# Inverse row sums of attention by DMA through DRAM instead of through TensorE, and the projection weights' load two steps later

## The chip, the cores and the metric

One core of a Trainium2 chip runs the whole program. The metric is the device time of one execution in microseconds (us). Before the change it was 2995.99 us, the median of three runs (2994.96, 2995.99 and 3002.38).

## The reference, cut to what matters

A layer of a language model on 2048 tokens of width 512: an embedding with a low-rank addition, an attention block with 16 heads of width 128, and a mixture of experts. The change lies in the attention:

```python
scores = jnp.einsum('bqhd,bkhd->bhqk', q, k) / ATTN_SCALE
scores = jnp.where(causal[None, None], scores, jnp.zeros((), dtype=scores.dtype))
max_v = jnp.max(jnp.abs(scores), axis=-1, keepdims=True)
sgn = jnp.sign(scores)
attn_w = sgn * jnp.exp(sgn * scores - max_v)
attn = attn_w / (jnp.sum(jnp.abs(attn_w), axis=-1, keepdims=True) + 1e-06)
z = jnp.einsum('bkhd,bhqk->bqhd', v, attn)
out = jnp.einsum('bqhd,hdm->bqm', z, W_O) + b_O
```

The division by the row sums can be made after the product with v: z of a query is its unnormalised sum times the inverse of that query's row sum. It is this inverse that the change carries on another way.

## The kernel before, in words

The program has four phases, one after the other: embedding, attention, output projection with routing, experts. All that the change touches is in `attention_phase`.

The attention runs 16 heads, and in each head 16 steps, one for each tile of 128 queries. The tiles go in four groups of four; `GROUPS = [0, 1, 3, 2]` says that a head works through the tiles 0 to 3, 4 to 7, 12 to 15 and 8 to 11. A tile with index i has i + 1 blocks of 128 keys, so the first steps of a head are short and the later ones long. The first head is written out, the next fourteen are a hardware loop of two heads each, and the last is written out with some further steps behind it, in which the pipeline runs empty.

Every engine has its own instruction stream, written step by step, and waits on semaphores. In step i of a head:

- PE makes the scores of tile i (`scores`), turns the weights of the tile three steps back (`turn`, f32 transposes into `p_turn`), multiplies the tile four steps back with v (`values`, into `p_z`), and in between makes the next head's projections (`project`, into the one bank `p_proj`, in steps 6 to 15 and 0 and 1);
- ACT takes the absolute value and the sign of the scores (`abs_and_sign`), the exponential of the tile one step back, the upper half of the turned weights (`high_halves`, `wt_hi`), and splits a piece of the expert weights (`piece_high`), which have nothing to do with the attention;
- DVE reads the projections (`read_projection`), makes the lower halves (`low_halves`, `wt_lo`), sums the tile two steps back (`sum_up`), and finds the maximum of tile i;
- POOL adds the rotary parts, multiplies the exponential by the sign (`put_sign`), and makes the lower halves of projections, z and expert pieces;
- SP issues the DMAs: in every step it waits until POOL is done with the expert piece of the step before, stores that piece, and loads the piece for the next step. In step 2 it also loads the q, k and v weights of the head after next into `w_in` (768 KB) and its `bv`; for that it first waits until DVE has split the weights that lie there (`w_low`, also in step 2).

The inverse sums of a group of four tiles go this way, with g the number of the group in its head, and steps over 15 in the next head:

- step 4g+5, DVE, `inverses`: adds 1e-6 to the four sums (`total_eps`), takes the reciprocal (`inv_total`, 128 partitions by 4 tiles), and multiplies the identity by each of the four columns (`diag`, 128 by 512);
- step 4g+6, PE, `row_of_inverses`: a product of ones with `diag` in f32, so that every partition has the row of 512 inverses, in the bank of `p_z` that is free;
- step 4g+7, ACT, `copy_inverses`: copies the row to `inv_row`;
- step 4g+8, `read_z`: DVE multiplies `p_z` by `inv_row` into z, ACT (`z_high`) and POOL (`z_low`) split it in halves, and SP stores them.

So `diag` comes in steps 5, 9, 13 and 1, the product in steps 6, 10, 14 and 2, the copy in steps 7, 11, 15 and 3, and z in steps 8, 12, 0 and 4. In its step each engine does these in a fixed place: DVE reads z ahead of its first `wt_lo`, and makes `diag` behind the sum; PE makes the product behind the values of the step, ahead of the projections; ACT copies at the start of its step, and splits z just ahead of the expert piece.

Of the kernel before, what the change touches and what calls it, by code (L numbers as in the profile page):

```python
# [10 lines left out]
P = 128  # L11
# [10 lines left out]
NT = T // P  # L22
# [275 lines left out]
def attention_phase(nc, d, x_hi, x_lo, early):  # L298
# [6 lines left out]
    with ExitStack() as ctx:  # L305
# [4 lines left out]
        ones = sb("ones", [P, P])  # L310
# [15 lines left out]
        diag = sb("diag", [P, 4, P])  # L326
        inv_row = sb("inv_row", [P, 512])
# [11 lines left out]
        consts_set = sem("b_consts_set")  # L339
# [23 lines left out]
        diag_done = sem("diag_done")  # L363
        inv_row_done = sem("inv_row_done")
        inv_row_copied = sem("inv_row_copied")
# [25 lines left out]
        WO_AT = 4  # L391
        SPLIT_AT = FILL + NPB - NT
        WARM = H // 2 - 1

        def heads(eng, step):
# [7 lines left out]
            for i in range(NT + LAG + 2):  # L403
                step(H - 1, (H - 1) % 2, i, False)
# [31 lines left out]
        def _(sp):  # L436
# [28 lines left out]

            load_piece(0, 0)
            load_piece(0, 1)

            def step(h, parity, i, prev):
# [15 lines left out]
                if i == 2 and prev is not False:  # L485

                    load(h + 2, parity)
                got = group_at(h, i, LAG + 2, prev)
                if got:
# [3 lines left out]
                    sp.dma_start(d["z"][GROUPS[g]][:, rows, :], z_half[:, :, :]).then_inc(z_out, 16)  # L493

# [7 lines left out]
        def _(pe):  # L502
            pe.wait_ge(consts_set, 1)

# [52 lines left out]
            def row_of_inverses(h, g):  # L557

                pe.wait_ge(diag_done, 4 * h + g + 1)
                wait(pe, z_read, 4 * h + g)  # L560
                pe.matmul(p_z[(g + 1) % 2][:, :], ones[:, :], diag[:, :, :].rearrange("p j n -> p (j n)"), start=True,
                          stop=True).then_inc(inv_row_done, 1)

            def values(h, parity, p, quarter):
# [4 lines left out]
                if quarter == 0:  # L569
                    if p % 4 == 0:  # L570
                        wait(pe, z_read, 4 * h + q - 1)
                        wait(pe, inv_row_copied, 4 * h + q)
# [14 lines left out]
            def step(h, parity, i, prev):  # L587
# [14 lines left out]
                if got := group_at(h, i, LAG, prev):  # L602
                    row_of_inverses(got[0], got[2])
# [12 lines left out]
        def _(v):  # L616
            v.memset(ones[:, :], 1.0).then_inc(consts_set, 1)
            v.tensor_scalar(bqk[:, :, :], bqk[:, :, :], WS, None, ALU.mult).then_inc(bias_scaled, 1)
            v.wait_ge(bias_scaled, 1)
            v.wait_ge(consts_set, 1)  # L620
# [68 lines left out]
            def inverses(h, g):  # L689
# [4 lines left out]
                v.wait_ge(eps_added, m + 1)  # L694
                v.reciprocal(inv_total[:, :], total_eps[:, :]).then_inc(inv_done, 1)
                v.wait_ge(inv_done, m + 1)
                wait(v, inv_row_done, m)
                v.scalar_tensor_tensor(diag[:, :, :],
                                       ident[:, :].rearrange("p (a n) -> p a n", a=1).to_broadcast([P, 4, P]), ZS / PS,
                                       inv_total[:, :].rearrange("p (j a) -> p j a", a=1).to_broadcast([P, 4, P]),  # L700
                                       ALU.mult, ALU.mult).then_inc(diag_done, 1)
# [13 lines left out]
            def read_z(h, g):  # L715
                m = 4 * h + g
                v.wait_ge(pv_done, m + 1)
                v.wait_ge(inv_row_copied, m + 1)
                wait(v, z_split, m)
                v.tensor_tensor(z[:, :], p_z[g % 2][:, :], inv_row[:, :], ALU.mult).then_inc(z_read, 1)  # L720
# [5 lines left out]
            def step(h, parity, i, prev):  # L726
# [4 lines left out]
                if got := group_at(h, i, LAG + 2, prev):  # L731
                    read_z(got[0], got[2])
# [24 lines left out]
        def _(act):  # L757
# [49 lines left out]
            def copy_inverses(h, g):  # L807
                m = 4 * h + g
                act.wait_ge(inv_row_done, m + 1)
                wait(act, z_read, m)  # L810
                act.activation(inv_row[:, :], p_z[(g + 1) % 2][:, :], ACT.Copy).then_inc(inv_row_copied, 1)

# [21 lines left out]
            def step(h, parity, i, prev):  # L834
                behind = lagged(h, i, LAG, prev)
                if got := group_at(h, i, LAG + 1, prev):
                    copy_inverses(got[0], got[2])
# [20 lines left out]
                if got := group_at(h, i, LAG + 2, prev):  # L858
                    z_high(got[0], got[2])
# [10 lines left out]
        def _(pool):  # L870
# [52 lines left out]
            def step(h, parity, i, prev):  # L923
# [7 lines left out]
                if got := group_at(h, i, LAG + 2, prev):  # L931
# [768 lines left out]
```

## Time and profile before

| | |
|---|---|
| median of three runs | 2995.99 us |
| the profiled execution | 2984.55 us |
| its span, first to last instruction | 2982.6 us |
| mean granted TensorE clock | 0.941 of 2.4 GHz |
| busy PE, DVE, ACT, POOL | 87%, 75%, 62%, 64% of the span |

The span is that of one execution taken by the profiler; what lies around it is 1.95 us. Busy shares are means over four phases with different limits, so they say little of the attention by itself; the phase lies from about 100 to 2022 us. In the rows below, a line is one group of instructions or one instruction: its place in the kernel (L698), the engine, the operation, what it writes and reads, its shape. In a timeline the first two numbers are its start and its length in us, and the brackets tell how long the engine stood idle ahead of it and who ended that. SPq is SP's queue of DMA issues; there the length is that of the issue, not of the transfer.

### The profile page before, as it was taken

How to read it: one execution, taken by the hardware profiler on the slowest of the kernel's cores; microseconds unless marked ns; L12 is line 12 of the kernel's file. 1: busy time of each engine (PE TensorE's matmuls, PEld its weight loads, DVE VectorE, ACT ScalarE, POOL GpSimd, SP SyncE). 2: the span in 40 equal slices, each digit the busy share in tenths (PEclk: the TensorE clock that was granted, in tenths of full speed). 3: DMA queues.
4: the chain of work that ended last, by engine and by line, in shares of the span. 5: the costliest groups of instructions: out<-in, count | busy, mean ns of one | idle time of the engine just before them, and what ended most of it. 6: DMA issues, size and time to landing. Idle time of an engine off the chain costs nothing. (4 is left out here: it accounts for less than half of the span.)

```text
span 2982.6 us, 71193 instructions
## 1 busy us (share of the span) xinstructions
PE 2585.7 (87%) x23968; PEld 1774.1 (59%) x23968; DVE 2223.9 (75%) x4318; ACT 1850.2 (62%) x3747; POOL 1901.3 (64%) x1944
## 2 busy tenths in 40 slices
PE   7688988988898888889898898877997999999993
PEld 2356666656566566566565665653444666777772
DVE  6388988988989888889899898884775444444553
ACT  1187887887877878778778778780002444444542
POOL 5377776777777777777777787661112665666662
PEclk9889999999999999999999999888998999999997
DMA  5032122121221221221212212224414888888888
GB/s 165 31 109 82 48 72 69 51 74 46 71 75 47 68 72 49 72 68 52 73 58 61 73 44 68 80 80 178 174 48 146 198 204 186 210 185 184 191 190 237
DMA packets 188154, 312.44 MB, mean 105 GB/s; under 512 B 18560, under 2 KB 119808, under 8 KB 181312
## 3 DMA queue, kind: packets, MB, share of 16 engines
q1 hardware_dynamic: 149344, 214.31, 22.1%
q0 software_dynamic: 37632, 91.25, 15.6%
q8 instruction: 155, 2.54, 0.4%
q10 hardware_dynamic: 864, 3.03, 0.3%
q14 instruction: 159, 1.30, 0.1%
HBM read 357.28 MB, written 122.70 MB: 161 GB/s over the span
## 5 line engine op out<-in xcount | busy, mean ns | idle before, releaser
L907 POOL TENSOR_TENSOR a<-a,sign 128x512 f32<-128x512 f32 (+3 forms) x640 | 661.2, 1058 | 256.3 <-ACT a L792 240.5
L711 DVE SCALAR_TENSOR_TENSOR wt_lo<-p_turn,wt_hi 128x512 f16<-128x512 f32 (+3 forms) x640 | 372.0, 604 | 147.2 <-ACT wt_hi L803 144.1
L786 ACT ACTIVATE a<-p_score 128x512 f32<-128x512 f32 (+3 forms) x640 | 360.6, 563 | 125.5 <-PE p_score L538 124.7
L553 PE MATMUL p_turn<-ident_a,a 128*128 128x128 f32 x2176 | 352.5, 281 | 76.7 <-DVE wt_lo L711 65.5
L579 PE MATMUL p_z<-wt_hi,v_hi 128*128 128x128 f16 x2176 | 400.0, 224 | 18.3 <-DVE wt_lo L711 18.1
L579 PE MATMUL p_z<-wt_lo,v_hi 128*128 128x128 f16 x2176 | 400.3, 224 | 0.0
L579 PE MATMUL p_z<-wt_hi,v_lo 128*128 128x128 f16 x2176 | 399.9, 224 | 0.0
L803 ACT ACTIVATE wt_hi<-p_turn 128x512 f16<-128x512 f32 (+3 forms) x640 | 355.3, 576 | 63.7 <-PE p_turn L553 63.3
L553 PEld LDWEIGHTS p_turn<-ident_a,a 128*128 128x128 f32 x2176 | 262.7, 144 | 211.6 <-issue 109.6
L1449 POOL DMA_INDIRECT scratch_sum<-y,tok_at x160 | 253.8, 1586 | 209.6 <-ACT y L1518 106.9
L1479 PE MATMUL p_up<-xd_hi,wd 128*128 128x128 f16 x3840 | 345.1, 221 | 37.0 <-DVE xd_lo L1554 20.6
L787 ACT ACTIVATE sign<-p_score 128x512 bf16<-128x512 f32 (+3 forms) x640 | 364.9, 570 | 0.0
L1479 PE MATMUL p_up<-xd_lo,wd 128*128 128x128 f16 x1920 | 335.8, 221 | 0.0
L1479 PEld LDWEIGHTS p_up<-xd_hi,wd 128*128 128x128 f16 x3840 | 303.8, 99 | 44.8 <-issue 23.6
L686 DVE TENSOR_REDUCE total<-a 128x1 f32<-128x128 f32 (+15 forms) x256 | 326.4, 1275 | 0.3 <-POOL a L907 0.3
L792 ACT ACTIVATE a<-a,bias 128x128 f32<-128x128 f32 (+15 forms) x256 | 317.9, 1242 | 5.8 <-DVE bias L680 5.8
L882 POOL TENSOR_TENSOR by_cos<-by_cos,by_sin 128x512 f32<-128x512 f32 x128 | 162.5, 1270 | 200.3 <-DVE by_sin L651 200.3
L538 PE MATMUL p_score<-k_hi,q_hi 128*128 128x512 f16 (+3 forms) x640 | 229.0, 358 | 59.9 <-ACT sign L787 47.5
L515 PE MATMUL p_proj<-x_hi,w_hi 128*128 128x512 f16 x512 | 212.9, 416 | 62.2 <-DVE by_sin L651 56.3
L579 PEld LDWEIGHTS p_z<-wt_hi,v_hi 128*128 128x128 f16 x2176 | 219.1, 101 | 42.9 <-issue 38.2
L916 POOL TENSOR_TENSOR we<-we_in,we 128x320 f16<-128x320 f32 x256 | 205.3, 802 | 45.0 <-ACT we_in L828 44.9
L538 PE MATMUL p_score<-k_hi,q_lo 128*128 128x512 f16 (+3 forms) x640 | 229.8, 359 | 0.0
(184 smaller groups left out, 6854.1 us busy)
## 6 DMA issues: line engine op xcount, KB each, us to landing
wd<-scratch_wsplit SPq DMA_DIRECT2D x160, 1280.0 KB
we_in<-in_wexp SPq DMA_DIRECT2D x256, 160.0 KB, 2.5
scratch_wsplit<-we SPq DMA_DIRECT2D x256, 160.0 KB, 2.2
scratch_z<-z_half SPq DMA_DIRECT2D x64, 256.0 KB, 2.0
zs<-scratch_z SPq DMA_DIRECT2D x16, 1024.0 KB, 10.8
w_in<-in_wqkv SPq DMA_DIRECT2D x16, 768.0 KB, 4.2
sum<-scratch_sum SPq DMA_DIRECT2D x8, 1024.0 KB, 10.0
scratch_sum<-in_zero SPq DMA_DIRECT2D x18, 256.0 KB, 4.8
```

What stands on the lines that cost most here:

```text
L538: last = pe.matmul(p_score[s][:, 0:m], qx[parity][:, i * P:(i + 1) * P], kx[parity][:, c0:c0 + m], start=(x == 0), stop=(x == 2))
L553: last = pe.transpose(p_turn[s][:, j * P:(j + 1) * P], a[i % 4][:, (b + j) * P:(b + j + 1) * P], ident[:, :])
L579: last = pe.matmul(p_z[q % 2][:, cols], vx[parity][:, b, :], wx[p % 2][:, b, :], start=(b == 0 and x == 0), stop=(b == i and x == 2))
L686: v.tensor_reduce(total[:, i % 4:i % 4 + 1], a[i % 4][:, 0:P * (i + 1)], AX.X, ALU.add, apply_absolute_value=True).then_inc(total_done, 1)
L711: v.scalar_tensor_tensor(wt_lo[p % 2][:, b:b + m, :], p_turn[(bank_no(p) + n) % 2][:, 0:m * P].rearrange("p (j n) -> p j n", j=m), PS, wt_ ...
L786: act.activation(a[i % 4][:, c0:c0 + w], p_score[s][:, 0:w], ACT.Abs, scale=SCORE).then_inc(abs_done, 1)
L787: act.activation(sign[i % 4][:, c0:c0 + w], p_score[s][:, 0:w], ACT.Sign).then_inc(sign_done, 1)
L792: act.activation(a[i % 4][:, 0:P * (i + 1)], a[i % 4][:, 0:P * (i + 1)], ACT.Exp, bias=bias[:, i % 4:i % 4 + 1]).then_inc(exp_done, 1)
L803: act.activation(wt_hi[p % 2][:, b:b + m, :], p_turn[(bank_no(p) + n) % 2][:, 0:m * P].rearrange("p (j n) -> p j n", j=m), ACT.Copy, scale ...
L907: pool.tensor_tensor(a[i % 4][:, cols], a[i % 4][:, cols], sign[i % 4][:, cols], ALU.mult).then_inc(signed_done, 1)
L1449: pool.indirect_dma_start(d[f"sum{a}"], at, y[n % G][:, :], None, compute_op=ALU.add).then_inc(added[a], 16)
L1479: last = pe.matmul(p_up[u % 2][:, m * P:(m + 1) * P], we[u][:, half, w], x[u % 2][:, c, :], start=(c == 0 and p == 0), stop=(c == DC - 1 a ...
```

## The change

- `diag`, `row_of_inverses` with its `ones`, and `copy_inverses` go, with their semaphores.
- In step 4g+6 SP writes `inv_total` to a small DRAM buffer (`inverses_out`), one contiguous 16 bytes of each partition, so that the four inverses of a partition lie side by side: 128 x 4 becomes one row of 512. In step 4g+7 SP waits for that DMA and reads the row back, broadcast to 128 partitions (`inverses_in`), into one of two `inv_row` tiles.
- `read_z` and all that follows it (`z_high`, `z_low`, the store) move from step 4g+8 to 4g+9. It is now a scalar_tensor_tensor that also applies the constant ZS / PS, and reads the row with a step of four elements, since token n of tile j lies at 4n + j.
- DVE waits ahead of the reciprocal until the DMA of the group before has read `inv_total`.
- SP loads the weights of the head after next in step 4 instead of step 2.
- The last head has one step more.

```diff
-        diag = sb("diag", [P, 4, P])
-        inv_row = sb("inv_row", [P, 512])
+        inv_row = [sb(f"inv_row{i}", [P, 512]) for i in range(2)]
...
+        LOAD_AT = 4
...
-            for i in range(NT + LAG + 2):
+            for i in range(NT + LAG + 3):
                 step(H - 1, (H - 1) % 2, i, False)
...
+            def inverses_out(h, g):
+                sp.wait_ge(inv_done, 4 * h + g + 1)
+                sp.dma_start(d["inv"][g % 2:g % 2 + 1, :].rearrange("a (p j) -> (a p) j", p=P), inv_total[:, :]).then_inc(
+                    inv_out, 16)
+
+            def inverses_in(h, g):
+                sp.wait_ge(inv_out, 16 * (4 * h + g + 1))
+                sp.dma_start(inv_row[g % 2][:, :], d["inv"][g % 2:g % 2 + 1, :].to_broadcast([P, 512])).then_inc(
+                    inv_row_in[g % 2], 16)
...
-                if i == 2 and prev is not False:
-
+                if i == LOAD_AT and prev is not False:
                     load(h + 2, parity)
-                got = group_at(h, i, LAG + 2, prev)
+                got = group_at(h, i, LAG + 3, prev)
...
+                if got := group_at(h, i, 3, prev):
+                    inverses_out(got[0], got[2])
+                if got := group_at(h, i, 4, prev):
+                    inverses_in(got[0], got[2])
...
-            def row_of_inverses(h, g):
-
-                pe.wait_ge(diag_done, 4 * h + g + 1)
-                wait(pe, z_read, 4 * h + g)
-                pe.matmul(p_z[(g + 1) % 2][:, :], ones[:, :], diag[:, :, :].rearrange("p j n -> p (j n)"), start=True,
-                          stop=True).then_inc(inv_row_done, 1)
...
+                wait(v, inv_out, 16 * m)
                 v.reciprocal(inv_total[:, :], total_eps[:, :]).then_inc(inv_done, 1)
-                v.wait_ge(inv_done, m + 1)
-                wait(v, inv_row_done, m)
-                v.scalar_tensor_tensor(diag[:, :, :],
-                                       ident[:, :].rearrange("p (a n) -> p a n", a=1).to_broadcast([P, 4, P]), ZS / PS,
-                                       inv_total[:, :].rearrange("p (j a) -> p j a", a=1).to_broadcast([P, 4, P]),
-                                       ALU.mult, ALU.mult).then_inc(diag_done, 1)
...
-                v.wait_ge(inv_row_copied, m + 1)
+                v.wait_ge(inv_row_in[g % 2], 16 * (2 * h + g // 2 + 1))
                 wait(v, z_split, m)
-                v.tensor_tensor(z[:, :], p_z[g % 2][:, :], inv_row[:, :], ALU.mult).then_inc(z_read, 1)
+                by_tile = lambda row: row[:, :].rearrange("p (j n) -> p j n", n=P)
+                v.scalar_tensor_tensor(by_tile(z), by_tile(p_z[g % 2]), ZS / PS,
+                                       inv_row[g % 2][:, :].rearrange("p (n j) -> p j n", n=P), ALU.mult,
+                                       ALU.mult).then_inc(z_read, 1)
...
-            def copy_inverses(h, g):
-                m = 4 * h + g
-                act.wait_ge(inv_row_done, m + 1)
-                wait(act, z_read, m)
-                act.activation(inv_row[:, :], p_z[(g + 1) % 2][:, :], ACT.Copy).then_inc(inv_row_copied, 1)
```

## Rows read from the trace of the kernel before

**Rows 1.** Windows: stretch, length, busy PE, PEld, DVE, ACT, POOL, clock, DMA.
```profile
165.00:2022.00 1857.00, 1629.67 (x15014) 1140.98 (x15014) 1637.43 (x2351) 1482.12 (x2990) 1382.38 (x1502) 0.94 0.22 65
...
641.56:699.83 58.27, 53.05 (x472) 36.01 (x470) 55.83 (x75) 51.50 (x101) 48.92 (x51) 0.97 0.17 50
...
632.50:639.30 6.80, 5.52 (x18) 2.42 (x19) 6.26 (x10) 6.51 (x15) 4.36 (x6) 0.50 0.26 75
```

**Rows 2.** One tile's instructions (diag, z): ns min/median/max, first and last start.
```profile
L698 DVE SCALAR_TENSOR_TENSOR diag<-ident_a,inv_total x64: 691/1391/1411, 164.4 to 2010.6; 128x512 f32<-128x512 f32 x64
...
L720 DVE TENSOR_TENSOR z<-p_z,inv_row x64: 676/682/693, 181.7 to 2018.9; 128x512 f32<-128x512 f32 x64
```

**Rows 3.** Timeline of DVE, steps 1 to 7 of one head.
```profile
615.79 0.78 DVE L698 SCALAR_TENSOR_TENSOR diag<-ident_a,inv_total 128x512 f32<-128x512 f32 x1
616.49 0.54 DVE L711 SCALAR_TENSOR_TENSOR wt_lo<-p_turn,wt_hi 128x384 f16<-128x384 f32 x1
...
621.16 0.69 DVE L711 SCALAR_TENSOR_TENSOR wt_lo<-p_turn,wt_hi 128x512 f16<-128x512 f32 x1 [0.99 <-ACT wt_hi L803]
...
623.25 1.76 DVE L624 SCALAR_TENSOR_TENSOR w_lo<-w_in,w_hi 128x1536 f16<-128x1536 f32 x1 [0.61 <-ACT w_hi L761]
...
632.90 0.56 DVE L711 SCALAR_TENSOR_TENSOR wt_lo<-p_turn,wt_hi 128x384 f16<-128x384 f32 x1 [2.41 <-ACT wt_hi L803]
...
634.50 1.41 DVE L698 SCALAR_TENSOR_TENSOR diag<-ident_a,inv_total 128x512 f32<-128x512 f32 x1
635.83 0.51 DVE L672 TENSOR_TENSOR a<-a,mask 128x128 f32<-128x128 f32 x1
...
641.56 0.75 DVE L647 SCALAR_TENSOR_TENSOR by_cos<-p_proj,bqk,cos 128x512 f32<-128x512 f32 x1 [0.76 <-PE p_proj L515]
```

**Rows 4.** Timeline of PE, step 2 of the same head.
```profile
618.99 1.08 PE L561 MATMUL p_z<-diag,ones 128*128 128x512 f32 x2
619.90 0.60 PE L553 MATMUL p_turn<-ident_a,a 128*128 128x128 f32 x4
```

**Rows 5.** Timeline of ACT, steps 3 and 4 of the same head.
```profile
623.12 0.59 ACT L811 ACTIVATE inv_row<-p_z 128x512 f32<-128x512 f32 x1
623.60 0.60 ACT L786 ACTIVATE a<-p_score 128x512 f32<-128x512 f32 x1
...
628.08 0.70 ACT L817 ACTIVATE z_half<-z 128x512 f16<-128x512 f32 x1
630.69 0.47 ACT L827 ACTIVATE we<-we_in 128x320 f16<-128x320 f32 x1 [1.92 <-DMA we_in<-in_wexp]
```

**Rows 6.** Timeline of SP's issues, then who waited, in total, times, longest.
```profile
625.19 0.33 SPq L440 DMA_DIRECT2D w_in<-in_wqkv  x1
...
627.02 0.47 SPq L453 DMA_DIRECT2D we_in<-in_wexp  x1
...
ACT we L827 <- DMA we_in<-in_wexp: 43.1, 21, 4.4
```

**Rows 7.** Timeline of PE, steps 5 and 6 of the same head.
```profile
632.54 0.50 PE L538 MATMUL p_score<-k_hi,q_hi 128*128 128x384 f16 x1 [2.35 <-ACT sign L787]
...
635.96 2.08 PE L561 MATMUL p_z<-diag,ones 128*128 128x512 f32 x2 [1.24 <-DVE diag L698]
```

**Rows 8.** Timelines of DVE and PE, steps 13 and 14 of the head before.
```profile
580.57 1.39 DVE L698 SCALAR_TENSOR_TENSOR diag<-ident_a,inv_total 128x512 f32<-128x512 f32 x1
...
583.83 0.63 PE L553 MATMUL p_turn<-ident_a,a 128*128 128x128 f32 x4 [2.19 <-DVE wt_lo L711]
...
588.85 1.02 PE L561 MATMUL p_z<-diag,ones 128*128 128x512 f32 x2
```

**Rows 9.** DMA issues by line: KB each, median us from issue to landing.
```profile
we_in<-in_wexp SPq DMA_DIRECT2D x256, 160.0 KB, 2.5
...
scratch_z<-z_half SPq DMA_DIRECT2D x64, 256.0 KB, 2.0
...
bo<-in_bo SPq DMA_DIRECT2D x1, 256.0 KB, 3.4
```

More of the change, by code:

```diff
@@ L309, in attention_phase @@
         mask16 = sb("mask16", [P, P], BF16)
-        ones = sb("ones", [P, P])
         by_cos = [sb(f"by_cos{i}", [P, 512]) for i in range(2)]
@@ L337, in attention_phase @@
         p_z = [ps(f"p_z{i}", [P, 512]) for i in range(2)]
-        consts_set = sem("b_consts_set")
         mask_done = sem("mask_done")
@@ L362, in attention_phase @@
         inv_done = sem("inv_done")
-        diag_done = sem("diag_done")
-        inv_row_done = sem("inv_row_done")
-        inv_row_copied = sem("inv_row_copied")
+        inv_out = sem("inv_out")
+        inv_row_in = [sem(f"inv_row_in{i}") for i in range(2)]
         wt_turned = sem("wt_turned")
@@ L502, in _ @@
         def _(pe):
-            pe.wait_ge(consts_set, 1)
             def project(h, parity, k, quarters):
@@ L571, in values @@
                         wait(pe, z_read, 4 * h + q - 1)
-                        wait(pe, inv_row_copied, 4 * h + q)
                     pe.wait_ge(proj_split, NPB * h + 3 * (i // 4) + 3)
@@ L601, in step @@
                 score(2)
-                if got := group_at(h, i, LAG, prev):
-                    row_of_inverses(got[0], got[2])
                 fill((0,))
@@ L616, in _ @@
         def _(v):
-            v.memset(ones[:, :], 1.0).then_inc(consts_set, 1)
             v.tensor_scalar(bqk[:, :, :], bqk[:, :, :], WS, None, ALU.mult).then_inc(bias_scaled, 1)
             v.wait_ge(bias_scaled, 1)
-            v.wait_ge(consts_set, 1)
             def w_low(n):
@@ L730, in step @@
                     read_projection(got[0], (parity + got[1]) % 2, got[2])
-                if got := group_at(h, i, LAG + 2, prev):
+                if got := group_at(h, i, LAG + 3, prev):
                     read_z(got[0], got[2])
@@ L835, in step @@
                 behind = lagged(h, i, LAG, prev)
-                if got := group_at(h, i, LAG + 1, prev):
-                    copy_inverses(got[0], got[2])
                 if i < NT:
@@ L857, in step @@
                     high_halves(behind[0], behind[2], (3,))
-                if got := group_at(h, i, LAG + 2, prev):
+                if got := group_at(h, i, LAG + 3, prev):
                     z_high(got[0], got[2])
@@ L930, in step @@
                     proj_low(filler[0], (parity + filler[1]) % 2, filler[2])
-                if got := group_at(h, i, LAG + 2, prev):
+                if got := group_at(h, i, LAG + 3, prev):
                     z_low(got[0], got[2])
@@ L1692 @@
     d["z"] = nc.dram_tensor("scratch_z", [NB, P, 2 * H, 512], F16).ap()
+    d["inv"] = nc.dram_tensor("scratch_inv", [2, 512], F32).ap()
     d["rows"] = nc.dram_tensor("scratch_rows", [T + P, ROW], F32).ap()
```

## The prediction

> **What bounds the kernel now.** I read the busy times by stretch first, then the waits that ended longest, then the timelines of one head, engine by engine. The attention phase takes 1857 of 2982.6 us, with PE and DVE each busy for 88% of it and the TensorE clock granted at 0.94 on average [rows 1]: no engine is idle enough to be ignored, and the bound changes with the step. Sixteen heads of sixteen steps run nearly alike, some 116 us each, so I work through one head (SP issues its w_in load at 625.19 us) and multiply. The reader should see three regimes. From step 7 to step 13 DVE runs almost without a gap (55.8 of 58.3 us) [rows 1], so what DVE loses there is time. From step 13 to 15 DVE waits for ACT, ACT for PE's transposes, and PE itself starts when DVE's wt_lo comes (2.19 us idle) and then runs on [rows 8]. From step 1 to 5 the path leaves DVE for PE, then ACT: DVE idles 0.99, 0.61 and 2.41 us for ACT [rows 3], and ACT idles 1.92 us for a DMA [rows 5].
>
> That DMA wait is SP's doing. In step 2 SP stands at the w_in load until DVE's w_lo (623.25 + 1.76 us) is done; only then, at 625.19, does it issue 768 KB, and the expert piece that ACT wants in step 4 goes out at 627.02, behind it [rows 3, 6]. ACT gets it at 630.69. The piece takes 3.6 us where the median is 2.5. Over the kernel ACT waits 43.1 us in 21 places for such pieces [rows 6].
>
> **The inverse row before.** Per group of four tiles: DVE's diag (median 1391 ns, 691 at best), two f32 matmuls of PE (1.08 us the pair, 2.08 at half clock) and an ACT copy (0.59) [rows 2, 4, 5, 7]. All three go. Costs are taken from start to start, so that overlap isn't counted twice.
>
> **Steps 1 to 5.** On the path from DVE's wt_lo of step 1 to its wt_lo of step 5 (616.49 to 632.90):
> - diag of step 1, 616.49 - 615.79 = 0.70 us [rows 3];
> - the inverse matmuls of step 2, which stand ahead of the transpose that ACT waits for: 619.90 - 618.99 = 0.91 [rows 4];
> - ACT's copy in step 3: 623.60 - 623.12 = 0.48 [rows 5];
> - ACT's z_high moves from step 4 to behind step 5's transposes: about 0.6 (0.70 less overlap) [rows 5];
> - the wait for the piece: 1.92 [rows 5]. SP passes step 2 without standing, and the piece of step 4 goes out without 768 KB ahead of it.
>
> Together 4.61 us on ACT, less what z costs more in step 1 (below, 0.35): 4.26. DVE caps that. Its work ahead of 632.90 ends at 632.90 - 2.41 = 630.49; without its two smaller waits (1.60), diag (0.70) and step 4's z (0.6), and with 0.35 more in step 1, it would end at 627.94. Then the moved z of step 5 comes (0.96 start to start), so wt_lo starts at 628.9: **4.0 us gained.**
>
> **Steps 5 to 7.** Diag of step 5 goes: 635.83 - 634.50 = 1.33. DVE's 0.76 us wait for the projection goes too, since PE loses the 1.24 us wait for diag and the 2.08 us of matmuls ahead of that projection [rows 3, 7]: **2.1 us.** PE is late there also because its clock was at half (0.50, the 1.2 GHz level) from 632.5 to 639.3, after the 2.35 us in which it waited for ACT's sign [rows 1, 7].
>
> **Steps 7 to 13.** DVE-bound. Two diags go (1.39 long as in step 5, so 1.33 from start to start), and z moves from steps 8 and 12 to 9 and 13, as many as before: 2 x (1.33 - 0.35) = **2.0 us.** PE can follow, since it idled 2.19 us before step 13's transpose [rows 8].
>
> **Steps 13 to 15.** PE-bound; the inverse matmuls of step 14 (1.02 long) give back about **0.9 us** [rows 8].
>
> **What is added.** *The strided z.* The old z takes 682 ns median [rows 2]; a scalar_tensor_tensor of the same 512 columns with one operand in PSUM, all contiguous, takes 0.69 us (wt_lo at 621.16) [rows 3], so the third factor is free. No row of this trace shows a DVE read with a step of four words. The lower bound is 0.69 us. A gain is excluded, since columns and operands are the same. As the upper bound I take 1.39, the one 512-column row that runs at half pace [rows 2], though there the cause may be another: that one reads both operands from SBUF, beside POOL. z is nearer to its own row by operands but not by stride; I take the middle, 1.04, so 0.35 more.
> The Trainium skill (Vector Engine (DVE) Microarchitecture Reference, section 5.2, "The SBUF access granule: adjacent pairs") speaks against this read: a port keeps its rate only on runs of two or more adjacent words, and single-word hops cost 1.73 to 2.50 ns per column instead of 1.05. By its figures, with its 75 ns per instruction, z would be an estimated 0.96 to 1.36 us, and the forecast below would become 2882 to 2900. No row of the kernel before shows it.
>
> *The two DMAs.* SP issues inv_out in step 6 of a group, inv_in in step 7, and z reads in step 9. A 256 KB store lands in 2.0 us, and a row broadcast to 128 partitions, as inv_in is, in 3.4 beside other loads [rows 9]. The 16-byte rows of inv_out aren't shown; between 2.0 and 3.4 again, as I have no reason for less. The tightest round is the one over steps 2, 3 and 5, the short steps: the diags of steps 1 and 5 start 18.7 us apart, 4.7 us a step, so from SP's step 2 to DVE's step 5 are 14 us, less the 4.0 gained: 10 against 4 to 7. Hidden, at nothing; without that cover the excess falls on DVE in step 5, once a head. SP waits for inv_done and inv_out with the next step's piece behind it, but both were signalled a step before. DVE's new wait for inv_out ahead of its reciprocal stands on a DMA of the group before, several steps old.
>
> *The moved load.* In step 4 nothing holds it, as w_lo was done in step 2. It goes behind the load of piece 5 and ahead of that of piece 6, which ACT wants at the end of step 6, a step of 4.7 us after its issue; behind 768 KB it takes 3.6. Hidden with about 1 us to spare.
>
> *What moves with z.* ACT's z_high is counted above for step 5; in steps 1, 9 and 13 it stands behind the transposes that DVE waits for. POOL's z_low goes into steps 1, 5, 9 and 13, where POOL has waits of its own; without them the next tile's signs would come later by its length. SP's store of z goes one step later too, behind that step's piece; only the z_high of the next group, four steps on, waits for it. bv's load moves with w_in's. The last head has one step more, which holds only its last z; that waits for PE's last values as before. I set all of this at nothing.
>
> **The sum.** 4.0 + 2.1 + 2.0 + 0.9 = 9.0 us per head. At four of these places a second engine follows within half a microsecond (DVE behind ACT in step 5, ACT behind DVE in step 6, PE behind DVE in steps 9 and 13), so part will turn into new waits; I keep five sixths, 7.5 us (a choice, not a row). Fourteen middle heads give 105; the first and the last have only part of the terms, 6 together. The profiled execution took 2984.55 us (span 2982.6): 2984.6 - 111 = 2873.6. The median of the runs shown, 2995.99, lies 11.4 above it: **2885 us.**
>
> **The rivals.**
> 1. *Only DVE's work counts.* Its idle time of steps 2 to 5 stays because PE's or ACT's chain turns out the limit there. For it: PE idles little between 616 and 630. Against it: ACT's 1.92 us wait has a plain cause. Left are the diags, 0.70 + 3 x 1.33 - 4 x 0.35 = 3.3 us per head, 49 in all with the ends: 2947 us. Chance 0.20.
> 2. *The stall moves, and doesn't go.* Piece 6 comes as late behind the load in step 6 as piece 4 did: ACT waits 1.92 us there, of which 5/6 x 14 heads = 22 us come back: 2907 us. Against it: the 1 us of slack above. Chance 0.14. That the change doesn't do what it says is this case: the wait would only have another step.
> 3. *Slower: the clock.* PE loses 64 pairs of matmuls, and its clock is at half where it has just waited 2.35 us [rows 1, 7]. The mean of 0.94 over 1857 us is some 14 us at half per head. Were PE to stand longer for DVE, the low stretches could grow over the PE-bound steps 13 to 15. Each further microsecond at half costs half a microsecond, so it decides from 15 us more per head (2 x 7.5); at 20 more, (10 - 7.5) x 14 = 35 us slower: 3031 us. Against it: the change shortens the waits that went ahead of the low stretches. Chance 0.05.
>
> **How the numbers follow.** Forecast 0.58, rivals 0.20, 0.14 and 0.05; 0.03 is left for an outcome near no change. Below, z at its lower bound (4 x 0.35) and no loss to new waits give 10.4 us per head, 152 in all, 2844 us; above, the range takes in rival 1: 2844 to 2950. What a measurement of this kernel can tell from no change is about 0.3%, 9 us. Faster by over 0.3%: 0.92; within it 0.03; slower 0.05.
>
> **What would show it.** Right: L827's wait for we_in near zero in the middle heads; DVE's idle of 2.41 us in step 5 under 0.5; no half-rate stretch after step 4; z between 0.69 and 1.39 us, with no wait for the row; heads near 109 us. Wrong: a wait of z for its DMA, z above 1.4 us, ACT waiting for a piece in step 6, or a lower mean clock. The forecast fails most easily in the five sixths, and in steps 1 to 5, where three engines hand over.

## The result, and the profile after

The changed kernel takes **2843.05 us** (median of four runs, 2840.17 to 2846.0) against 2995.47 for the kernel before beside it: ratio 0.949, interval 0.9475 to 0.9508. The forecast was 2885, in a range of 2844 to 2950, so the time lies just under the lower end. The profiled execution took 2844.72 us (span 2842.8), the one of before 2984.55: from profile to profile the gain is 139.8 us where 111 were forecast.

The busy times by stretch, of the kernel after: first the attention phase, then the four stretches of the prediction for one head (the fifth head of sixteen, as in [rows 1]); columns as there.

```profile
165.00:1880.00 1715.00, 1501.37 (x14885) 1091.09 (x14883) 1578.96 (x2287) 1450.59 (x2927) 1355.31 (x1502) 0.99 0.28 81
579.47:592.29 12.82, 11.39 (x122) 8.45 (x121) 11.28 (x21) 12.10 (x28) 9.15 (x13) 1.00 0.45 128
592.29:598.91 6.62, 6.10 (x47) 3.56 (x44) 6.03 (x12) 6.62 (x16) 5.16 (x7) 1.00 0.63 224
598.91:654.36 55.45, 48.57 (x447) 33.46 (x448) 53.73 (x74) 50.08 (x99) 49.02 (x54) 1.00 0.21 60
654.36:673.56 19.20, 17.01 (x196) 13.42 (x197) 15.50 (x25) 13.90 (x27) 12.71 (x14) 1.00 0.23 67
```

Both windows of the attention phase end 3 us behind the start of the last z: 1857 us before, 1715 now, and the granted clock rose from 0.94 to 0.99 [rows 1]. In the four stretches of the head the clock is at its upper level, 2.4 GHz; before, the stretch 632.50 to 639.30 stood at 0.50, the lower level, 1.2 GHz [rows 1]. Over the 14 middle heads PE spent 12.2 us per head at the lower level before, and 1.2 now.

A head runs from DVE's third wt_lo of step 1 to the same of the next head. I cut it at the events that the prediction used and took the mean over the 14 middle heads, each from start times in the timelines. The last column is the prediction's raw sum, before it kept five sixths:

| stretch | its end | before | after | gain | forecast |
|---|---|---|---|---|---|
| steps 1 to 5 | DVE's wt_lo of step 5 (632.90, 592.29) | 16.63 | 12.79 | 3.84 | 4.0 |
| 5 to 7 | DVE's first by_cos (641.56, 598.91) | 9.06 | 6.61 | 2.45 | 2.1 |
| 7 to 13 | PE's transposes at 699.83, 654.36 | 58.13 | 55.56 | 2.57 | 2.0 |
| 13 to 15 | PE's transposes two tiles on | 19.10 | 18.10 | 1.00 | 0.9 |
| to step 1 | DVE's third wt_lo | 14.10 | 14.29 | -0.19 | 0 |
| head | | 117.02 | 107.35 | 9.67 | 9.0 |

The prediction's 4.0 holds diag and z of step 1, which lie ahead of the third wt_lo and so in the last stretch of the head before; the account at the end puts them there.

The new operations, in the answers on the tile z (count, then ns minimum/median/maximum), on the waits (total, times, longest) and on the DMA issues (KB, median us from issue to landing), kernel after:

```profile
L716 DVE SCALAR_TENSOR_TENSOR z<-p_z,inv_row x64: 1049/1079/1114, 185.3 to 1877.0; 128x512 f32<-128x512 f32 x64
...
DVE z L716 <- DMA inv_row<-scratch_inv: 1.4, 3, 1.0
...
DVE wt_lo L706 <- ACT wt_hi L801: 63.1, 84, 4.2
...
ACT we L819 <- DMA we_in<-in_wexp: 14.0, 10, 3.2
...
inv_row<-scratch_inv SPq DMA_DIRECT2D x64, 256.0 KB, 3.4
...
scratch_inv<-inv_total SPq DMA_DIRECT2D x64, 2.0 KB, 2.8
```

z went from 0.682 [rows 2] to 1.079 us, and it hardly waits for its row (1.4 us in the whole kernel). ACT's wait for pieces fell from 43.1 us in 21 places [rows 6] to 14.0 in 10; the 31.3 us of it that lay in step 4 of the heads became 0.3. The row is in time by little, though. SP's issues in steps 2 to 4 and DVE's z of step 5, same head, kernel after:

```profile
582.62 0.38 SPq L467 DMA_DIRECT2D scratch_inv<-inv_total  x1
...
587.79 0.36 SPq L474 DMA_DIRECT2D inv_row<-scratch_inv  x1
...
590.66 0.33 SPq L438 DMA_DIRECT2D w_in<-in_wqkv  x1
...
591.22 1.09 DVE L716 SCALAR_TENSOR_TENSOR z<-p_z,inv_row 128x512 f32<-128x512 f32 x1
```

By the landing times of the two issues the row arrives at 591.14, 8.52 us after the first issue, and z starts 0.08 us later. Over the 14 middle heads it starts 0.08 to 1.35 us behind the landing (median 0.65), and in two of them it had to wait, 0.2 and 0.3 us. Where z plainly waits for the row, in the experiments, it also starts 0.08 us behind the landing, so 0.08 is no margin.

### The profile page after: what moved, and what is told of

Read it like the earlier page. It is cut to its first block and busy times, and to the rows that moved or that the text cites. A ratio compares the mean times of both kernels' runs of the same rounds, so it can differ in the third digit from the quotient of the medians.

```text
span 2842.8 us, 70790 instructions
## 1 busy us (share of the span) xinstructions
PE 2456.0 (86%) x23840; PEld 1723.1 (61%) x23840; DVE 2164.9 (76%) x4253; ACT 1818.6 (64%) x3683; POOL 1874.2 (66%) x1944
## 5 line engine op out<-in xcount | busy, mean ns | idle before, releaser
L897 POOL TENSOR_TENSOR a<-a,sign 128x512 f32<-128x512 f32 (+3 forms) x640 | 640.5, 1027 | 226.7 <-ACT a L790 209.5
L565 PE MATMUL p_turn<-ident_a,a 128*128 128x128 f32 x2176 | 346.6, 278 | 76.9 <-DVE wt_lo L706 65.4
L583 PE MATMUL p_z<-wt_hi,v_hi 128*128 128x128 f16 x2176 | 392.5, 222 | 18.2 <-DVE wt_lo L706 18.2
L583 PE MATMUL p_z<-wt_hi,v_lo 128*128 128x128 f16 x2176 | 392.7, 222 | 0.0
L583 PE MATMUL p_z<-wt_lo,v_hi 128*128 128x128 f16 x2176 | 392.7, 222 | 0.0
L790 ACT ACTIVATE a<-a,bias 128x128 f32<-128x128 f32 (+15 forms) x256 | 323.9, 1265 | 1.3 <-DVE bias L680 1.3
L527 PE MATMUL p_proj<-x_hi,w_hi 128*128 128x512 f16 x512 | 199.9, 390 | 89.2 <-DVE by_sin L651 85.0
L550 PE MATMUL p_score<-k_lo,q_hi 128*128 128x512 f16 (+3 forms) x640 | 223.9, 350 | 0.0
L550 PE MATMUL p_score<-k_hi,q_lo 128*128 128x512 f16 (+3 forms) x640 | 223.8, 350 | 0.0
```

Source lines behind the costliest of these rows:

```text
L550: last = pe.matmul(p_score[s][:, 0:m], qx[parity][:, i * P:(i + 1) * P], kx[parity][:, c0:c0 + m], start=(x == 0), stop=(x == 2))
L565: last = pe.transpose(p_turn[s][:, j * P:(j + 1) * P], a[i % 4][:, (b + j) * P:(b + j + 1) * P], ident[:, :])
L583: last = pe.matmul(p_z[q % 2][:, cols], vx[parity][:, b, :], wx[p % 2][:, b, :], start=(b == 0 and x == 0), stop=(b == i and x == 2))
L790: act.activation(a[i % 4][:, 0:P * (i + 1)], a[i % 4][:, 0:P * (i + 1)], ACT.Exp, bias=bias[:, i % 4:i % 4 + 1]).then_inc(exp_done, 1)
L897: pool.tensor_tensor(a[i % 4][:, cols], a[i % 4][:, cols], sign[i % 4][:, cols], ALU.mult).then_inc(signed_done, 1)
```

## The experiments

Theory: the raw sum of the single steps is right, and the new arrangement opens no new wait. Rivals: DVE's work alone counts; the gain is one of the clock; the parts hide one another. The kernels are the kernel before or after with one edit.

**The load alone.** The kernel before, with the load of w_in in the fifth step:

```diff
-                if i == 2 and prev is not False:
+                if i == 4 and prev is not False:
                     load(h + 2, parity)
```

> The kernel before with one edit: the load of w_in in step 4 instead of 2. Theory (the terms of the sum add up undiscounted, and the clock rises where PE's long waits go): ACT's 1.92 us wait in step 4 goes, DVE's 0.76 us wait behind the projection goes with the half-rate stretch behind it, 2.7 us per head, 14 heads: about 38 us faster than before, 2957 us; ACT waits for pieces some 12 us in all instead of 43. Rival (the stall only moves): ACT waits as long in step 6, no change, 2995 us. Rival (only DVE's own work counts): no change, 2995 us.

Measured: 2937.78 us, ratio 0.9818 (0.9789 to 0.9847), a gain of 56 us where 38 were expected. A middle head takes 113.78 us, 3.24 less where 2.7 were expected: 2.24 in steps 1 to 5, 1.02 in 5 to 7. The 14 middle heads make 45 us of it. Who waited for pieces, as in [rows 6], this kernel:

```profile
ACT we L826 <- DMA we_in<-in_wexp: 13.1, 8, 4.6
```

The load's share in steps 1 to 5 is the 1.92 us wait of [rows 5] and a little more. It doesn't come back in step 6, which was the second rival of the prediction: in the middle heads ACT waits there once, for 0.3 us.

**The load back.** The kernel after, with the load in the third step again:

```diff
-        LOAD_AT = 4
+        LOAD_AT = 2
```

> The changed kernel with the load of w_in back in step 2. Theory: ACT's wait in step 4 is back, 1.9 us per head or somewhat more, and PE's half-rate stretch behind it, 27 to 38 us: 2870 to 2881 us. Rival (with diag and the inverse product gone, the stall has cover): 2843 us as the changed kernel. Rival (the load is most of the gain): above 2920 us.

Measured: 2925.59 us, ratio 0.9776 (0.9743 to 0.9809): 82 us lost where 27 to 38 were expected. Steps 1 to 5 take 18.39 us (after: 12.79), more than before the change. SP, ACT and DVE in steps 2 to 5 of the fifth head, this kernel:

```profile
604.26 0.33 SPq L438 DMA_DIRECT2D w_in<-in_wqkv  x1
...
605.22 0.37 SPq L467 DMA_DIRECT2D scratch_inv<-inv_total  x1
...
606.57 0.47 SPq L451 DMA_DIRECT2D we_in<-in_wexp  x1
...
609.96 0.33 SPq L474 DMA_DIRECT2D inv_row<-scratch_inv  x1
```

```profile
611.09 0.47 ACT L819 ACTIVATE we<-we_in 128x320 f16<-128x320 f32 x1 [4.25 <-DMA we_in<-in_wexp]
...
612.78 0.49 ACT L801 ACTIVATE wt_hi<-p_turn 128x384 f16<-128x384 f32 x1
```

```profile
613.45 1.07 DVE L716 SCALAR_TENSOR_TENSOR z<-p_z,inv_row 128x512 f32<-128x512 f32 x1 [5.58 <-DMA inv_row<-scratch_inv]
614.44 0.55 DVE L706 SCALAR_TENSOR_TENSOR wt_lo<-p_turn,wt_hi 128x384 f16<-128x384 f32 x1
```

I had expected ACT's old wait for the piece, and it is there, longer. What I had not seen is the other queue effect: SP stands at the load until w_lo is done, so the 2 KB of inverses go out behind it and behind its 768 KB. They land 4.72 us after their issue (2.05 in the kernel after), the row is asked for only then, and z waits 5.58 us. Most of that is SP's standing: the first issue comes 8.79 us into the head, against 3.15 in the kernel after, while from there to the row's landing pass 8.15 us, against 8.52. The slow landing takes the time that the wait for SP's next step takes in the kernel after. Both waits end close together (wt_hi is ready at 613.27, z starts at 613.45), so each covers most of the other. The two halves of the change thus aren't independent: with the old load the row comes too late for z. The load gives 56 us alone, everything else 70 (2995.5 - 2925.6), and both 152. What is over, 26 us, arises in steps 1 to 5, and other stretches give part of it back: there the rest of the change gains 1.60 us per head behind the early load (14.39 to 12.79) and loses 1.76 behind the old one (16.63 to 18.39). What each of the two waits has of that, no run separates.

**The later z alone.** The kernel before, with z and all that follows it one step later (one of four such places; the last head gets its further step):

```diff
-                if got := group_at(h, i, LAG + 2, prev):
+                if got := group_at(h, i, LAG + 3, prev):
```

> The kernel before with one edit: z read, split and stored one step later; diag, product and copy stay. Theory: in step 4 ACT's time without z_high only lengthens its wait for the piece, since that is set by the DMA; no change, 2990 to 2998 us. Rival (moving z is a gain by itself, 0.6 us in step 4 and POOL's 1.2 us ahead of the rotary sum in steps 0, 8 and 12): 15 to 40 us faster, 2955 to 2980 us.

Measured: 2987.74 us, ratio 0.9981 (0.996 to 1.0002): no difference clear of the noise, as expected. Moving z is no part of the gain by itself. The sum hides a shift, though: per head, steps 7 to 15 gain 2.09 us (part of it by the clock: 8.3 us at half rate instead of 12.2), and steps 5 to 7 and the last stretch lose 0.38 and 1.57.

**DVE's diag back.** The kernel after, and behind each reciprocal DVE computes diag again, which nobody reads:

```diff
                 v.reciprocal(inv_total[:, :], total_eps[:, :]).then_inc(inv_done, 1)
+                v.wait_ge(inv_done, m + 1)
+                v.scalar_tensor_tensor(diag[:, :, :], ...).then_inc(diag_done, 1)
```

> The changed kernel with DVE's diag back in its place, read by no one. Theory: 0.70 + 3 x 1.33 = 4.7 us per head come back on DVE, 65 to 70 us: 2908 to 2913 us; if PE's waits behind DVE in steps 9 and 13 bring the half-rate stretches back, more, up to 2930. Rival (DVE has slack once the rest is gone): under 30 us, below 2873 us.

Measured: 2927.83 us, ratio 0.9779 (0.975 to 0.9809), 85 us lost; 5.1 per middle head, some 71 of the 85: 0.0 in steps 1 to 5, 0.4 in 5 to 7, 3.6 in 7 to 13, -0.4 in 13 to 15 and 1.5 behind them, where diag of step 1 stands. Two heads' steps 7 to 13, this kernel (first and second middle head, columns as above):

```profile
285.48:343.83 58.35, 49.80 (x447) 34.08 (x448) 55.68 (x76) 50.55 (x99) 50.45 (x53) 0.97 0.22 58
396.34:456.37 60.03, 51.48 (x447) 34.48 (x448) 55.76 (x76) 50.54 (x99) 50.45 (x53) 0.94 0.21 56
```

The heads alternate between these two. Against 55.46 in most heads of the kernel after, the better one loses 2.89. Its two diags take 2.25 from start to start; the clock, at 0.97 there against 1.00, leaves the rest open. The other head loses 1.68 more, with the clock at 0.94. So DVE's work is the larger part, in steps 7 to 13 and at step 1; and what it makes PE wait costs again by the clock.

**PE's product back.** The kernel after, with an f32 product of the old size in PE's old place, which nobody reads:

```diff
                 score(2)
+                if got := group_at(h, i, LAG, prev):
+                    row_of_inverses(got[0], got[2])
                 fill((0,))
```

> The changed kernel with an f32 product of the same shape back on PE at the old place, behind the reciprocal, read by no one. Theory (PE's product lay on the path in steps 2 and 14 alone, 0.9 us each): 1.8 us per head, 25 us: 2868 us; PE's other two products hide behind DVE. Rival (PE hides all four): 2843 us. Rival (PE is the bound everywhere): 4 x 0.9 us, 50 us and more: above 2893 us.

Measured: 2853.75 us, ratio 0.9521 (0.9486 to 0.9555). Per middle head only 0.4 us: 0.59 in steps 1 to 5, 0.0 up to step 13, 0.2 in 13 to 15, the rest given back. All five times lie above all four of the kernel after, by 10.7 us in the medians where 25 were expected; the ratios' intervals overlap, and the middle heads hold 6 of the 10.7.

**The row read in order.** The kernel after, with z reading inv_row without the step of four words (z is then scaled by the inverses of other queries):

```diff
-                                       inv_row[g % 2][:, :].rearrange("p (n j) -> p j n", n=P), ALU.mult,
+                                       by_tile(inv_row[g % 2]), ALU.mult,
```

> The changed kernel with z reading the row's first 512 words in order instead of with a step of four, so each query of z is scaled by another's inverse sum; nothing else differs. Theory (the step costs the difference between 1080 and 682 ns, and DVE is the bound where z stands): z takes 0.69 us; 4 x 0.4 = 1.6 us per head, 22 us less: 2821 us. Rival (the strided read is hidden in DVE's waits): 2843 us.

Measured: 2850.84 us, ratio 0.9516 (0.9483 to 0.955): no gain where 22 us were expected, though z takes 0.692 us. Steps 7 to 13 of the first middle head took 56.73 us in this kernel, against 55.46 in most heads of the kernel after, and the clock there points to the reason:

```profile
275.23:331.96 56.73, 50.26 (x447) 33.92 (x448) 53.42 (x74) 50.05 (x99) 48.62 (x53) 0.97 0.23 59
```

Stretches at half rate come back behind PE's wait for DVE's by_sin in step 7, 2.9 us per head on average (1.2 in the kernel after, 12.2 in the one before). Whether this is what eats the gain, and what such stretches cost elsewhere, is asked by the four kernels that follow.

**PE kept busy in its waits.** Products of 128x512 in f16 that nobody reads, placed where PE stands, into a PSUM bank that is free there. In the kernel with the load back, 14 of them:

```diff
+            def keep_busy(parity, bank, times):
+                for n in range(times):
+                    pe.matmul(bank[:, :], q_hi[parity][:, 0:P], k_hi[parity][:, 0:512], start=True, stop=True)
...
                 flip(0)
+                if i == 6 and prev is not False:
+                    pe.wait_ge(proj_read, NPB * h + NPB)
+                    keep_busy(parity, p_proj, 14)
                 score(1)
```

> The kernel after with the load back in step 2 (2925.6 us), and 14 more f16 products of 128x512 on PE in step 6 of its order, ahead of the scores at which PE stood 4.17 us for ACT's sign; they are written to p_proj, which is free then, and nobody reads them. At 0.22 us each they take 3.0 us of those 4.17, so the wait for the piece (61.7 us over 14 heads) stays. Theory (a good part of what the load in step 2 costs is the half-rate stretch that follows PE's wait): the 7.3 us at half rate per head fall under 2, and the time falls by up to half of the difference, 2.6 us x 14 = 37: 2888 to 2910 us. Rival (the clock's stretches are hidden by the wait for the piece anyway): the stretches go, but the time stays at 2920 to 2930. Second rival: PE's extra work is itself in the way, over 2930.

Measured: 2923.47 us, ratio 0.9762 (0.9733 to 0.9791). PE in the fifth head, this kernel:

```profile
612.13 3.19 PE L590 MATMUL p_proj<-k_hi,q_hi 128*128 128x512 f16 x14
616.28 0.34 PE L550 MATMUL p_score<-k_hi,q_hi 128*128 128x384 f16 x1 [0.97 <-ACT sign L792]
```

The same wait in the kernel with the load back and without the products:

```profile
612.95 0.48 PE L550 MATMUL p_score<-k_hi,q_hi 128*128 128x384 f16 x1 [4.17 <-ACT sign L785]
```

PE's wait of 4.17 us becomes 0.97, half-rate time falls from 7.5 to 4.4 us per middle head, and the time stays: 113.4 us per head, against 112.8. z still waits for its row there, 81.0 us in 14 places. So the half-rate time that went, in steps 1 to 7, had cost nothing there; what remains as the load's price is the two DMA waits.

In the kernel with the row read in order, 8 products, and the same in the kernel after:

```diff
                 score(2)
+                if i == 7:
+                    wait(pe, z_read, 4 * h)
+                    keep_busy(parity, p_z[1], 8)
                 fill((0,))
```

> The kernel after with z reading its row in order (so that z is scaled by other queries' inverses; 2850.8 us), and 8 more f16 products of 128x512 on PE in step 7, ahead of the projection for which it stood 3.21 us for DVE's by_sin, written to the p_z bank that is free then; nobody reads them. 8 x 0.22 = 1.8 us, less than that wait. Theory (the 4 x 0.35 us that the contiguous read saves on DVE were given back by 2.9 us per head at half rate after this wait): the stretches of step 7 go, and the time falls below the kernel after, to 2822 to 2835 us. Rival (what DVE saves turns into PE's wait, whatever the clock): 2843 to 2855, with or without stretches.

> The kernel after with the same 8 products on PE in step 7, where it stood 2.51 us for DVE's by_sin: what they cost or give there. The kernel after has 1.2 us per head at half rate left, so both theories expect little: 2835 to 2846 us. If the products are in PE's way: 8 x 0.22 x 14 = 25 us at most, 2868.

Measured: 2835.7 us, ratio 0.948 (0.9456 to 0.9503), and 2845.29, ratio 0.9506 (0.9483 to 0.953). The same steps 7 to 13 of the first middle head, row read in order, with the products:

```profile
271.58:326.60 55.02, 50.15 (x456) 33.99 (x454) 53.40 (x74) 50.01 (x99) 48.59 (x53) 1.00 0.23 61
```

1.71 us less than without them, on the same work of DVE (53.40 and 53.42 us busy), with the clock at 1.00 instead of 0.97. The heads of the kernel without the products in which these steps have no half-rate time take the same 55.0 us. So the contiguous read's gain was real and was lost to the clock. By these two kernels, which differ in z's read alone and both keep the clock up (0.7 and 1.2 us per head at half rate), the strided read costs 0.78 us per head (107.28 and 106.50), or 9.6 us (2845.29 - 2835.7). In the kernel after itself the products do nothing, as expected: it has little half-rate time to lose.

In the kernel before, 8 products ahead of PE's wait for the sign, in step 6 of its order, and 8 in step 10:

```diff
+                if i == 6 and prev is not False:
+                    pe.wait_ge(proj_read, NPB * h + NPB)
+                    keep_busy(parity, p_proj, 8)
...
+                if i == 10:
+                    wait(pe, z_read, 4 * h + 1)
+                    keep_busy(parity, p_z[0], 8)
```

> The kernel before with 8 more f16 products of 128x512 on PE in step 6 of its order, where it stood 2.35 us for ACT's sign, and 8 in step 10, ahead of the inverse matmuls, where it stood 2.28 us for DVE's by_sin; nobody reads them. Theory (the clock's low stretches behind those two waits cost part of the time before, and their going is part of what the change gains): the 12.2 us at half rate per head fall under 6, and the time falls by 1 to 3 us per head, 14 to 42: 2953 to 2981 us. Rival (those stretches lie beside DVE's and ACT's work and cost nothing): within 0.3% of 2995. Second rival: the 3.5 us per head of added work stand in PE's way: over 3005.

Measured: 2969.02 us, ratio 0.9915 (0.9887 to 0.9942): 20 us faster than the kernel before beside it (2988.99), by adding work. Half-rate time falls from 12.2 to 4.9 us per head. Steps 1 to 7 don't gain (16.56 and 9.17 us); steps 7 to 13 take 57.56 and steps 13 to 15 18.40, together 1.27 us per head less. Heads of the kernel before show the size of one stretch, first steps 7 to 13 of a head without one (against 58.27 in [rows 1]), then steps 13 to 15 of two heads:

```profile
877.28:934.84 57.56, 51.95 (x471) 35.43 (x470) 55.57 (x75) 51.42 (x101) 48.88 (x51) 1.00 0.17 50
583.83:602.81 18.98, 18.98 (x198) 15.35 (x199) 15.08 (x24) 13.96 (x26) 10.18 (x12) 0.91 0.14 37
1053.63:1070.97 17.34, 17.34 (x198) 13.90 (x199) 14.90 (x24) 13.75 (x26) 10.28 (x12) 1.00 0.15 40
```

In steps 13 to 15 it is the same 198 matmuls, PE busy from end to end, 1.64 us apart by the clock alone; in steps 7 to 13, where DVE leads, one stretch costs 0.7. In the kernel after, steps 13 to 15 take 17.15 in the head 978.95 to 996.10, which has no such stretch.

**Two other ways to bring the row.** The kernel after, with the second DMA one step later:

```diff
-                if got := group_at(h, i, 4, prev):
+                if got := group_at(h, i, 5, prev):
                     inverses_in(got[0], got[2])
```

> The changed kernel with the row read back one step later, in step 8 of a group, so that z has one step of cover instead of two. Theory: in steps 8, 12 and 0 a step is 6 to 10 us long and covers the landing of 3.4 us; in step 4 the read goes behind the 768 KB of w_in, lands some 5 us later, and z of step 5 waits 1 to 3 us: 14 to 40 us, 2857 to 2885 us. Rival (the second step of cover isn't needed anywhere): 2843 us.

Measured: 2938.94 us, ratio 0.9813 (0.9779 to 0.9848): 96 us lost where 14 to 40 were expected. The read is then issued 0.97 us behind the w_in load, and DVE stands; SP, DVE and the total, this kernel:

```profile
608.35 0.33 SPq L438 DMA_DIRECT2D w_in<-in_wqkv  x1
...
609.32 0.35 SPq L474 DMA_DIRECT2D inv_row<-scratch_inv  x1
```

```profile
613.93 1.05 DVE L716 SCALAR_TENSOR_TENSOR z<-p_z,inv_row 128x512 f32<-128x512 f32 x1 [5.02 <-DMA inv_row<-scratch_inv]
...
DVE z L716 <- DMA inv_row<-scratch_inv: 78.9, 15, 6.0
```

One step costs 96 us, as much as the inverse path adds to the load's 56. Over the middle heads the read is issued 4.6 us later in the head than in the kernel after, and takes 4.9 us to land instead of 3.3. So most of z's wait is the later step, and the place behind the load adds some 1.6: the new path lives on an early issue, ahead of the load.

And the kernel after with the first DMA writing the row in the order in which z wants it, in elements of 4 bytes, so that z reads contiguously (z's edit is that of the row read in order):

```diff
-                sp.dma_start(d["inv"][...].rearrange("a (p j) -> (a p) j", p=P), inv_total[:, :])
+                sp.dma_start(d["inv"][...].rearrange("a (j p) -> p (a j)", p=P), inv_total[:, :], ...)
```

> The changed kernel with the turn made by the first DMA: it writes each of the 512 inverses as 4 bytes to its place, tile after tile, and z reads the row in order. Theory: 512 descriptors of 4 bytes land within the cover of a step (4 to 8 us), z takes 0.69 us, and DVE wins 1.6 us per head, 22 us: 2821 us, faster than both kernels. Rival (the small writes are slow and hold SP's row or the pieces): z waits for inv_row or ACT for a piece, above 2843 us.

Measured: 2933.19 us, ratio 0.9797 (0.9747 to 0.9848): 90 us lost where 22 gained were expected. SP in steps 2 to 4 of the fifth head, and the waits, this kernel:

```profile
599.12 0.39 SPq L467 DMA_DIRECT2D scratch_inv<-inv_total  x1
...
603.43 3.14 SPq L451 DMA_DIRECT2D we_in<-in_wexp  x1
...
609.52 0.33 SPq L474 DMA_DIRECT2D inv_row<-scratch_inv  x1
```

```profile
ACT we L819 <- DMA we_in<-in_wexp: 99.4, 40, 5.6
...
DVE z L716 <- DMA inv_row<-scratch_inv: 81.8, 15, 6.8
```

From the issue of the 2 KB to that of the row pass 10.4 us instead of 5.17, and ACT's wait for pieces grows sevenfold: the piece issued at 603.43 reaches ACT at 610.95, 7.5 us later. The strided z is the cheaper place for the turn.

## Why the prediction was wrong, and where it was right

**The raw sum held, partly by luck.** 9.0 us per head were worked out and 9.67 measured, and no single stretch is off by more than 0.6. Steps 1 to 5 gave 3.84 for 4.0: the prediction had 4.26 on ACT, capped by DVE, and both are near full now: ACT is busy for 12.10 and DVE for 11.28 of the 12.82 us, and from step 5 to 7 ACT for all of the 6.62. But diag of step 1 (615.79 to 616.49 [rows 3]) and the moved z of step 1 lie ahead of that stretch's start. Without these two, ACT's terms make 0.91 + 0.48 + 0.6 + 1.92 = 3.9, and the last stretch should have gained 0.70 - 0.35. It lost 0.19: DVE's total_eps, 128 by 4, takes 0.78 us in step 1 (median of the middle heads) where it took 0.17. At the end of the head, first before, then after:

```profile
734.70 0.17 DVE L693 TENSOR_SCALAR total_eps<-total 128x4 f32<-128x4 f32 x1
```

```profile
687.40 0.68 DVE L693 TENSOR_SCALAR total_eps<-total 128x4 f32<-128x4 f32 x1
```

The third experiment has the same loss behind step 15 (1.57), with 1.16 us for total_eps, so it comes with z's move; why the instruction is slow there isn't shown. Steps 7 to 13 gave 2.57 for 2.0. Heads without a half-rate stretch there take 57.56 before and 55.46 after, so 2.1 is DVE's work, as summed (by start times the two diags give 2.63 and the two z take 0.79), and the rest the clock. The load's part is shown by the first experiment, and that diag is most of steps 7 to 13 by the fourth.

**The failed step is the haircut: "I keep five sixths, 7.5 us (a choice, not a row)".** It stood for new waits at four places, where a second engine follows closely. No stretch of the table that holds one of them lost more than 0.2 of its raw term, so they did not come; and with 9.67 for 7.5, 14 heads make 30.4 us. 17.8 of them (1.27 x 14) are the clock, by the experiment on the kernel before: half-rate stretches in steps 7 to 15 that cost something, and that the change takes away with the waits ahead of them. Those in steps 5 to 7 seem to cost nothing: with the load back these steps take 6.47 us with 4.9 of them at half rate, and 6.61 in the kernel after with none. The prediction had the clock only as a risk, in rival 3, and named its relief without a price. The sign was in its own rows: a stretch at half rate behind a wait that the sum removes is a gain to be priced. The other 12.6 are the haircut itself; without the clock the heads gained 9.67 - 1.27 = 8.4, 93% of the sum rather than 83%. That the two add up so simply is an inference from the kernel before; how the clock would have gone in the kernel after without each single edit wasn't tried.

**The second term is the 11.4 us** that were added to get from the profiled execution to the median. The profiled execution of before, 2984.55, lay in the lower third of all its times (2978 to 3002); the one of after lies 1.7 above its median. That makes 13.1. With 30.4 from the heads, less 1.6 because all that lies outside the middle heads gave 4.4 (139.8 - 14 x 9.67) and not 6, these are the 42 us between 2885 and 2843. The same term lifted the lower end of the range: 2984.6 - 152 is 2833, and the clock's relief wasn't in that bound either.

**z** took 1.08 us where the prediction put 1.04, the middle of two far bounds. Its price per head, 0.78 and not 4 x 0.35, is that of two reads: in steps 1 and 9 the total_eps behind it takes 0.78 and 0.52 us where it takes 1.16 and 0.90 with the row read in order (medians of the two kernels with 8 products), so there the longer z costs next to nothing. The Trainium skill (Vector Engine (DVE) Microarchitecture Reference, section 5.2, "The SBUF access granule: adjacent pairs") gave an estimated 0.96 to 1.36, and the trace agrees, near the lower end.

**Right by the wrong weights.** PE's product was priced at 0.91 in step 2 and 0.9 in step 14; put back, it costs 0.59 and 0.2. The 1.00 us gained in steps 13 to 15 is therefore mostly clock: half of the middle heads of before had a stretch there, worth 1.64 each, 0.7 of it by the mean of the experiment on the kernel before. Diag in steps 1 and 5 was priced at 0.70 and 1.33; put back into the kernel after, it costs 1.5 (in the last stretch) and 0.4. In steps 5 to 7 ACT is the busier engine now, and diag lies beside it.

**The cover of the DMAs** was put at "10 against 4 to 7". It is 8.52 us from the first issue to the landing in the head shown, where z starts at once, and z waited in two heads of 14. The prediction added the two landings and left out that the second issue waits for SP's turn in the next step (582.62 to 587.79, of which the store takes 2.05). The conclusion held by a hair, which was luck; one step less of cover costs 96 us.

**The rivals.** Only DVE's work counts (2947): no; the load alone gives 56 us. The stall moves to step 6 (2907): no, ACT waits 14.0 us for pieces in all, of which 0.3 in the middle heads. Slower by the clock: the clock went the other way.

## What to carry to other kernels

Where a low clock follows a wait that an edit removes, price the stretch as part of the gain, from two otherwise equal places of the trace, and don't take a general discount for waits that no row shows. Follow a DMA that an engine waits for in its queue to the last issue ahead of it: a small transfer behind an instruction that holds the queue, or behind a large one, can cost more than the work that it replaced. Two edits that need each other show only where each half is put back: here they give 56 and 70 us apart, and 152 together.

## What the runs showed of the hardware that I had not expected

- **PE's clock and added work.** Sixteen products per head that nobody reads made the kernel before 20 us faster. The length of a wait alone doesn't tell whether the clock falls: PE's wait in step 7 is 2.51 us in the kernel after and in the kernel with the row read in order; in the heads shown the next product of 128x512 takes 0.39 us in the one and 0.61 in the other. The same view of PE, first the kernel after, then the other:

```profile
601.27 0.39 PE L527 MATMUL p_proj<-x_hi,w_hi 128*128 128x512 f16 x1 [2.51 <-DVE by_sin L651]
```

```profile
1142.71 0.61 PE L527 MATMUL p_proj<-x_hi,w_hi 128*128 128x512 f16 x1 [2.51 <-DVE by_sin L651]
```

- **One half-rate stretch has several prices.** 1.64 us in steps 13 to 15 of the kernel before (18.98 and 17.34), 0.7 in its steps 7 to 13 (58.27 and 57.56), 1.7 in the same steps of the kernel with the row read in order (56.73 and 55.0).
- **A small DMA behind a large one.** The 2 KB take 2.05 us from issue to landing in step 2 of the kernel after, 4.72 when issued 0.96 us behind 768 KB.
- **A DMA in elements of 4 bytes** (512 of them, 2 KB) goes with slower transfers around it: ACT's waits for pieces went from 14.0 to 99.4 us.
- **A tiny DVE instruction isn't always short.** total_eps, 128 by 4, took 0.17 us in step 1 of the kernel before, 0.78 in that of the kernel after and 1.06 with the row read in order (medians of the middle heads).
